# A state-space layer and a linear layer on eight cores: another preparation, and another order of the last column blocks

### Which function is being tuned?

```python
n  = layernorm(x)
K  = s4_kernel(Lambda, p, q, Vc @ Bp, Ct, exp(log_step), L)   # a row of 4096 taps
y  = irfft(rfft(n, 2 * L) * rfft(K, 2 * L))[..., :L] + D * n   # causal convolution along the row
x1 = x + layernorm(y)
n2 = layernorm(x1)
f  = n2 @ kernel + bias                                        # 4096 x 4096 weights
f += lora_B_eff @ (lora_A_eff @ n2) + lora_B_shared @ (lora_A_shared @ n2)
out = x1 + layernorm(f)
```

### What does the change do?

The constants `e2` and `identf` get a semaphore of their own, which `hrot` waits for in place of that of all seven constants. The band is loaded straight from the row `kz` in one partition, without the copy in memory, and its load is issued ahead of the stores of the bias. Two memsets go to the start of VectorE's program, the bias' low part is computed in the eleventh squaring step, and the end of the first norm moves from step 11 to step 13. ScalarE gets one Exp and one Sqrt on a constant near its start. In the last phase the order of the blocks is a list: blocks 5 and 6 of tiles 0 and 1, then block 7 of both, then the other tiles as before.

```diff
-        d_cst, d_col, d_row, d_pb = sem("d_cst"), sem("d_col"), sem("d_row"), sem("d_pb")
-        d_kz, d_band, d_bias = sem("d_kz"), sem("d_band"), sem("d_bias")
+        d_cst, d_rot, d_col, d_row, d_pb = sem("d_cst"), sem("d_rot"), sem("d_col"), sem("d_row"), sem("d_pb")
+        d_band, d_bias = sem("d_band"), sem("d_bias")
...
+        last_order = [(0, 0), (0, 1), (1, 0), (1, 1), (0, 2), (1, 2)] + [(t_i, b_i) for t_i in range(2, TT) for b_i in range(3)]
+        last_at = {tb_: n_ for n_, tb_ in enumerate(last_order)}
...
-            s.dma_start(out=e2s[:, :], in_=cin["e2"]).then_inc(d_cst, 16)
-            s.dma_start(out=idsf[:, :], in_=cin["identf"]).then_inc(d_cst, 16)
+            s.dma_start(out=e2s[:, :], in_=cin["e2"]).then_inc(d_rot, 16)
+            s.dma_start(out=idsf[:, :], in_=cin["identf"]).then_inc(d_rot, 16)
...
+            s.wait_ge(v_kz0, 1)
+            s.wait_ge(a_kz, 1)
+            s.dma_start(out=band[:, :], in_=bass.AP(kz, 0, [[640, 1], [1, P], [1, CH]])).then_inc(d_band, 16)
             s.wait_ge(v_bias, 1)
             for r, src in [(0, bhi), (1, blo)]:
                 s.dma_start(out=bias_scr[r:r + 1, :].rearrange("1 (p c) -> p c", p=P), in_=src[:, :]).then_inc(d_bias, 16)
             s.wait_ge(d_bias, 48)
             s.dma_start(out=bstk[96:98, :], in_=bias_scr).then_inc(d_bias, 16)
-            s.wait_ge(v_kz0, 1)
-            s.wait_ge(a_kz, 1)
-            s.dma_start(out=bass.AP(kz_t, 0, [[640, 1], [1, 640]]), in_=kz[:, :]).then_inc(d_kz, 16)
-            s.wait_ge(d_kz, 16)
-            s.dma_start(out=band[:, :], in_=bass.AP(kz_t, 0, [[1, P], [1, CH]])).then_inc(d_band, 16)
...
-            for t2 in range(TT):
-                for b, wsrc in enumerate((w5, w6, lbuf)):
-                    oc, n = NF + b, 3 * t2 + b
-                    if n < 8:
-                        t.wait_ge(v_f, (NF - 2) * TT + n + 1)
-                    else:
-                        t.wait_ge(v_last, n - 7)
...
+            for n, (t2, b) in enumerate(last_order):
+                wsrc, oc = (w5, w6, lbuf)[b], NF + b
+                if n < 8:
+                    t.wait_ge(v_f, (NF - 2) * TT + n + 1)
+                else:
+                    t0, b0 = last_order[n - 8]
+                    t.wait_ge(v_last, 3 * t0 + b0 + 1)
...
+            v.memset(epsc[:, :], EPS).then_inc(v_eps, 1)
+            v.memset(axb[3 * RANK:BK, :], 1.0).then_inc(v_one, 1)
...
-            v.wait_ge(d_cst, 16 * 7)
+            v.wait_ge(d_rot, 32)
             ts(hrot[:, :], e2s[:, :], col(10), OP.mult)
...
                 if i == 11:
+                    v.wait_ge(a_bias, 1)
+                    v.tensor_tensor(out=blo[:, :], in0=b128[:, :], in1=bhi[:, :], op=OP.subtract).then_inc(v_bias, 1)
+                if i == 13:
                     ln1_finish(0)
...
-            v.memset(axb[3 * RANK:BK, :], 1.0).then_inc(v_one, 1)
-            v.wait_ge(a_bias, 1)
-            v.tensor_tensor(out=blo[:, :], in0=b128[:, :], in1=bhi[:, :], op=OP.subtract).then_inc(v_bias, 1)
             first_evacs(0)
...
             def last_evac(t2, b):
-                n, oc = 3 * t2 + b, NF + b
+                n, oc = last_at[t2, b], NF + b
...
         def _(s):
+            s.wait_ge(v_eps, 1)
+            s.activation(out=cols[:, 13:14], in_=epsc[:, :], func=AF.Exp)
             s.wait_ge(d_col, 48)
             s.activation(out=cols[:, 0:1], in_=lscs[:, :], func=AF.Exp, scale=-1.0).then_inc(a_exp, 1)
             s.activation(out=cols[:, 1:2], in_=lscs[:, :], func=AF.Exp).then_inc(a_exp, 1)
             s.activation(out=xo[:, CH:CH + 1], in_=ctcs[:, :], func=AF.Identity, scale=0.5).then_inc(a_ct, 1)
+            s.activation(out=cols[:, 14:15], in_=epsc[:, :], func=AF.Sqrt)
```

More of the change, by code:

```diff
@@ L93, in build_nc @@
     f_scr = nc.dram_tensor("f_scr", [TOK, D], F32).ap()
-    kz_t = nc.dram_tensor("kz_scr", [1, 640], BF16)
     bias_scr = nc.dram_tensor("bias_scr", [2, D], BF16).ap()
@@ L543, in ffn_first @@
                          start=False, stop=True).then_inc(t_f0, 1)
-            t.wait_ge(d_cst, 16 * 7)
+            t.wait_ge(d_cst, 16 * 5)
             first_transposes(0)
@@ L613, in _ @@
                              start=False, stop=True).then_inc(t_ffn, 1)
-            for t2 in range(TT):
-                for b, wsrc in enumerate((w5, w6, lbuf)):
-                    oc, n = NF + b, 3 * t2 + b
-                    if n < 8:
-                        t.wait_ge(v_f, (NF - 2) * TT + n + 1)
-                    else:
-                        t.wait_ge(v_last, n - 7)
[L622 to L630, removed]
+            for n, (t2, b) in enumerate(last_order):
[5 more added lines that the diff above has]
+                    t.wait_ge(v_last, 3 * t0 + b0 + 1)
+                for f in range(FC):
+                    if t2 == 0 and b < 2 and f % 8 == 0:
+                        t.wait_ge((d_w5, d_w6)[b][f // 8], 16 * 8)
+                    if t2 == 0 and b == 2:
+                        t.wait_ge(d_w[f], 16 * (NF + 1))
+                    t.matmul(out=pffn[n % 8][:, :], lhsT=fmcol(f, t2), rhs=wsrc[:, 512 * f:512 * f + 512],
+                             start=(f == 0), stop=False)
+                t.matmul(out=pffn[n % 8][:, :], lhsT=axb[:, P * t2:P * t2 + P], rhs=bstk[:, 512 * oc:512 * oc + 512],
+                         start=False, stop=True).then_inc(t_last, 1)
         @block.vector
@@ L785, in ln_bias @@
                                        in1=rs[:, c1], op1=OP.mult).then_inc(sem_, 1)
-            v.memset(epsc[:, :], EPS).then_inc(v_eps, 1)
             for i in range(N_SQ):
@@ L810, in _ @@
                     k = i - 12
+                    if k == 0:
+                        v.wait_ge(d_cst, 16 * 5)
                     v.tensor_scalar(out=ghl[:, NS * k:NS * k + RANK], in0=sel[:, :], scalar1=gq[:, k:k + 1], scalar2=None,
@@ L960, in norm1 @@
                 s.activation(out=n1b[:, :], in_=xb[t_i % 3][:, :], func=AF.Identity, bias=nb1[:, c1], scale=rs1[:, c1]).then_inc(a_n1, 1)
-            s.wait_ge(v_eps, 1)
             s.wait_ge(v_l1, 1)
```

### Where does the old version spend its time?

One profiled execution on the slowest core, in us unless ns is written; L12 is line 12 of the kernel. 1 busy time (PEld: TensorE's weight loads), 2 busy tenths in 40 slices (PEclk: granted clock), 3 DMA queues, 4 the chain that ended last, 5 costly groups with the idle time before them and its releaser, 6 DMA issues.

```text
span 773.3 us, 11059 instructions; the slowest of 8 cores (763.8 to 773.3 us)
## 1 busy us (share of the span) xinstructions
PE 639.6 (83%) x3767; PEld 343.1 (44%) x3767; DVE 292.5 (38%) x678; ACT 253.4 (33%) x443; POOL 141.9 (18%) x270
## 2 busy tenths in 40 slices
PE   0783337557887887989999999999999899999992
PEld 0771225535565555544444444444444344444441
DVE  3452177683977886520011011011011323333443
ACT  1030176476767777510002011011011222333332
POOL 1200000530000000019434434438621000000000
PEclk9985578798999999999999999999999899999997
DMA  6999423797454513319999989999999399988884
GB/s 199 182 148 160 123 108 109 165 212 169 151 191 145 183 30 123 123 31 155 146 160 204 128 110 173 122 120 177 159 167 260 138 291 300 273 256 244 254 268 158
DMA packets 59391, 131.72 MB, mean 170 GB/s; under 512 B 11748, under 2 KB 44966, under 8 KB 54182
## 3 DMA queue, kind: packets, MB, share of 16 engines
q0 software_dynamic: 42176, 42.48, 42.2%
q1 hardware_dynamic: 17160, 88.52, 35.6%
HBM read 129.39 MB, written 44.06 MB: 224 GB/s over the span
## 4 chain that ended last, share of the span: by engine, by line
PE 73%; DVE 9%; DMA 7%; issue 6%; ACT 3%; SPq 1%; DVEq 0%; ACTq 0%; POOL 0%; POOLq 0%
PE pffn L601 25%; PE pffn L627 19%; PE pff L538 7%; PE pconv L498 4%; PE pffn L608 3%; DMA lbuf<-wk 3%; DMA bias_scr<-blo 2%; PE ptr L517 2%; DVE n2fm L763 2%; DVE ya L845 2%; ACT ya L1000 1%; PE psq L434 1%; DMA gq<-gateq 1%; PE pconv L503 1%; PE pax L522 1%
## 5 line engine op out<-in xcount | busy, mean ns | idle before, releaser
L601 PE MATMUL pffn<-lbuf,n2fm 128*128 128x512 bf16 x896 | 194.0, 379 | 1.2 <-DVE fst L882 1.2
L397 POOL DMA_DIRECT2D lbuf<-wk x192 | 102.4, 614 | 424.5 <-PE pff L538 184.9
L601 PEld LDWEIGHTS pffn<-lbuf,n2fm 128*128 128x128 bf16 x896 | 87.6, 98 | 107.2 <-issue 1.7
L627 PE MATMUL pffn<-w,n2fm 128*128 128x512 bf16 x512 | 114.6, 382 | 0.0
L902 DVE TENSOR_SCALAR_CACHE_REDUCE fst<-pffn 128x512 f32<-128x512 f32 x32 | 22.1, 691 | 207.1 <-PE pffn L612 206.6
L1028 ACT ACTIVATE fjunk<-fst 128x512 bf16<-128x512 f32 x32 | 20.2, 630 | 206.4 <-DVE fst L902 206.4
L627 PEld LDWEIGHTS pffn<-w,n2fm 128*128 128x128 bf16 x512 | 50.5, 99 | 62.0 <-issue 2.5
L627 PE MATMUL pffn<-lbuf,n2fm 128*128 128x512 bf16 x256 | 57.8, 381 | 3.8 <-DMA lbuf<-wk 3.7
L538 PE MATMUL pff<-lbuf,n2fm 128*128 128x512 bf16 x256 | 56.6, 379 | 1.1 <-DVE fst L882 1.1
L845 DVE SCALAR_TENSOR_TENSOR ya<-xb,ds,pconv 128x512 f32<-128x512 f32 x64 | 47.1, 736 | 19.4 <-PE pconv L498 13.3
L908 DVE TENSOR_SCALAR_CACHE_REDUCE fr<-pffn 128x512 f32<-128x512 f32 x24 | 16.6, 691 | 97.6 <-PE pffn L629 84.6
(11 more groups left out here) (189 smaller groups left out, 677.0 us busy)
## 6 DMA issues: line engine op xcount, KB each, us to landing
lbuf<-wk POOLq DMA_DIRECT2D x192, 128.0 KB, 11.9
xb<-u SPq DMA_DIRECT2D x8, 2048.0 KB, 10.7
x_scr<-xb SPq DMA_DIRECT2D x8, 2048.0 KB, 7.5
f_scr<-fst SPq DMA_DIRECT2D x40, 256.0 KB, 7.5
x1a<-x_scr SPq DMA_DIRECT2D x5, 2048.0 KB, 12.4
fr<-f_scr SPq DMA_DIRECT2D x8, 1280.0 KB, 11.4
y<-x1a SPq DMA_DIRECT2D x20, 512.0 KB, 4.0
w<-wk POOLq DMA_DIRECT2D x64, 128.0 KB, 11.5
```

Source lines behind the costliest of these rows:

```text
L397: g.dma_start(out=lbuf[:, 512 * f:512 * f + 512], in_=wk[P * f:P * f + P, col0:col0 + 512]).then_inc(d_w[f], 16)
L601: i = t.matmul(out=pffn[t2][:, :], lhsT=fmcol(f, t2), rhs=lbuf[:, 512 * f:512 * f + 512], start=(f == 0), stop=False)
L627: t.matmul(out=pffn[n % 8][:, :], lhsT=fmcol(f, t2), rhs=wsrc[:, 512 * f:512 * f + 512], start=(f == 0), stop=False)
```

### What were the times without the change?

| what | value |
|---|---|
| time, median of 3 runs (lowest to highest) | 773.97 us (773.71 to 814.43) |
| the profiled execution's own time | 774.82 us |
| its span on the slowest core (core 1) | 773.3 us |
| spans of the eight cores | 763.8 to 773.3 us |
| mean granted TensorE clock, by core | 0.930 to 0.944 |
| TensorE matmul busy | 639.6 us, 83% |
| VectorE busy | 292.5 us, 38% |
| ScalarE busy | 253.4 us, 33% |
| chain of waits: TensorE, VectorE, DMA | 73%, 9%, 7% |

### What was expected?

Early on, the prediction took a serial chain ending in the matrix band's load to bound the kernel. It summed 774 - 19.7 (preparation) - 6.9 (last phase) = 747.4 us, predicting 747 us, range 739 to 758.

### Faster or slower?

Faster: a run takes 3.6% less time than it did.

The changed kernel takes 745.63 us (745.05 to 746.16), the kernel before 773.84 us beside it on the same chip: a ratio of 0.964, with a 95% interval of 0.962 to 0.966, or 28.2 us less. The forecast was 747 us.

A forecast was written before the change was run, and what follows sets the result against it.

The forecast's parts named there:

- 19.7 us in the preparation: Before the first convolution: bias stores and kz's memory trip leave the chain, so the band lands near 69.2 instead of 88.96.
- 6.9 us in the last phase: Last phase: the new block order removes the 5.5 us wait for lbuf slices and 1.5 us in the next block.
- forecast to be ready 4.0 us earlier: Preparation: row kz was to be ready near 57.9 us, where it had been ready at 61.87.
- 2.3 us for `hrot`: Preparation: hrot starts 2.32 us earlier because it no longer waits for gq.
- 1.7 us for two table loads together: Preparation: two table loads taken out of the way, estimated at 1.7 us together.
- The band's load: 11 us forecast: Preparation: band's load, issued near 58.2 while lora loads fill the DMA engines, takes 11 us in place of 5.79.
- the slower way: Band's load: reading 128 overlapping windows from one partition takes 45 us, convolution starts 13.5 us later, 780 us; chance slower 0.02.
- nine tenths busy until about 80 us: Preparation: lora loads were said to keep the DMA engines nine tenths busy until about 80 us, in the DMA view.
- The slack for tile 0's later finish: Last phase: the evictions were said to have slack for tile 0 finishing later under the new order; no size given.
- The loop in between moved whole: Loop behind the preparation: its steps wait for each other, so it should move along whole with the earlier band.

### Why was the prediction right?

The forecast was 747 us, from 774, less 19.7 us in the preparation and 6.9 us in the last phase. The time was 745.6 us, and both terms were found where they were put.

**The main cause.** The load of the convolution's band waited in the sync engine's queue behind two small stores of the bias. The row `kz` that the band is made from was ready at 61.87 us; the stores, issued only from 65.5 us on, took 15.24 us while the lora loads filled the DMA engines, and landed 19 us after the row was ready. With the bias' stores put back in front of the band, and as late as before, the changed kernel took 760.9 us: 15.3 of the 28.2 us hang on that wait. With only the trip of the row through memory put back it took 752.3 us, 6.7 us more; with only the early Sqrt taken out and the end of the first norm back in its former step, 748.9 us, 3.2 us more; with only the former order of the last blocks, 751.8 us, 6.2 us more. These parts overlap (together they are 31.4 us), and the wait's worth depends on the others: with nothing but the order of the queue changed, the kernel before took 765.8 us, 7.5 us less, because the trip and the band's load, 7.3 us together behind the lora loads, then took 16.8 us amid them. The wait of `hrot` and the early Exp were not put back in any run; what they gave is read from the traces.

**The preparation: 19.7 us forecast, 22.3 measured on core 1** (the first convolution matmul at 68.56 us in place of 90.84). Two sizes were off and partly cancelled: the row `kz`, forecast to be ready 4.0 us earlier, was ready 7.6 us earlier, and the band's load took 1.4 us more than forecast. The 4.0 us were 2.3 us for `hrot`, which no longer waits for constants that it doesn't use, and 1.7 us for two table loads together, an estimate for which the forecast gave no row. The 2.3 us came true. The table loads were mis-sized: they brought some 5 us. `hrot` started 3.9 us earlier in all, since VectorE's first step came at 7.99 us in place of 9.50, the Exp table (a load of 1.28 us) being in place by then. Of the other 3.7 us most came from the Sqrt: with its table load back in the chain of squarings, and the first norm's end back in its former step, `kz` came 3.3 us later on core 1. Its table load held VectorE up for 1.4 us and made one squaring step 0.9 us longer, and behind that stop TensorE's granted clock was 0.50, the lower of its two levels (1.2 GHz), for ten microseconds, with steps of 1.87 us in place of 1.36. The forecast had no term for the clock. In that run the clock stayed at 1.00 behind the same stop on two of the eight cores, and there `kz` started at 54.7 and 55.1 us, against 57.0 to 57.3 on the five where it was 0.50 up to `kz`: about 2 of the 3.3 us come with the clock. The Trainium skill, page "ScalarE: Activation LUTs", section "What ACT_TABLE_LOAD costs", gives about 1,283 ns for the load and 1,380 ns more for a drain; the trace agrees on the first, with 1.28 us for the load, and no run here shows the second: in the kernel before, one activation ended at 47.77 us and the next began at 49.08, with nothing but the load between them.

**The band's load: 11 us forecast, 12.4 measured on core 1, 11.7 to 12.4 on the eight cores.** That it would take about twice its former 5.79 us amid the lora loads was right. The fear behind the slower way, that reading 128 overlapping windows out of one partition would be slow in itself, didn't come true: from memory, amid the same loads, the same bytes took 12.1 us. The Trainium skill, page "DMA: Bandwidth & Descriptors", section "Queues, rings and completion order", says that each DMA engine goes round between the queues that have work for it, a packet at a time; the trace agrees only as far as the band's load, 6.5 us when the lora loads ran out during it, took 12 to 12.4 us in the midst of them; no run here shows the turns themselves. One sum of the forecast is slightly off and bears on nothing measured: in the slow case that it named, a band load of 45 us begun at 58.2 would have ended 14.2 us after 88.96 and not 13.5. Its reading that the DMA engines were nine tenths busy until about 80 us is off too: their share was 1.00 up to 76 us and 0.43 in the two microseconds behind that.

**The last phase: 6.9 us forecast, 6.8 measured on core 1** (177.6 to 170.8 us). The wait for the last slices of `lbuf` and the slower block behind it both went, and both came back when the former order was put back, in a phase that began 24 us earlier than in the kernel before. The forecast was read from a core with one of the longest waits; over the eight cores the phase gained 1.0 to 6.9 us, and the size fits because the slowest cores are among those with the long wait. The slack for tile 0's later finish was there, as forecast, but it was used: VectorE's add for tile 1 waited 13.4 us for its row of x1, which is fetched only when tile 0 has been written out. TensorE waited for nothing in the phase.

**The loop in between moved whole**, as forecast: 22.3 us earlier at its start, 22.9 us at the start of the last phase.

### What carries over to other kernels?

A small store that nobody needs soon can be the longest item of a start-up chain if it stands in a queue ahead of a load that everybody needs: read the queue of the issuing engine in the order of the program, and ask of each wait in it who stands behind it. A transfer that is brought forward into a busy stretch gets longer, so its gain is to be taken from its duration amid that traffic, and gains of several such edits don't add: the same exchange in the queue was worth 7.5 us alone and 15.3 us with the others. A short stop in a chain of small matmuls costs more than its length where the granted clock falls behind it, which is to be looked up core by core, and a table load whose moment is free belongs where the engines are waiting for loads anyway.

### What did the runs show of the hardware that was not expected?

- The same two stores of the bias (16 KB together) took 6.6 us on core 1 and 14.8 us on core 5 of the same execution, issued within 0.6 us of each other, and on core 1 17.7 and 15.2 us in kernels that issued them some 12 and 22 us later. What makes the difference isn't shown. The slowest core sets the time, so a wait for such a store costs its long case.
- After a stop in which TensorE was busy for 0.79 of 2 us the granted clock was at its lower level (0.50) for the ten microseconds and more that followed, while the engine was busy 1.76 of every 2 us in the steps of the chain. On two other cores of the same execution it stayed at 1.00 behind the same stop, and their row `kz` came about 2 us earlier.
- A load of 128 overlapping windows of 1 KB out of one partition took as long as one from memory: 12.36 and 12.07 us amid the lora loads, 6.52 and 5.79 us behind most of them.
